# Two cross-attention stages: value products singly behind each pair of transposed score tiles, or two back to back behind each second pair

**Profiler page.** How to read it: one execution, slowest core, us unless ns; L and a number is a source line. 1 busy time by engine, 2 the same in 40 slices (tenths; PEclk the granted TensorE clock), 3 DMA queues, 4 the chain that set the end, 5 groups by cost and what they waited for, 6 DMA issues and landing times. The chain is left out here.

```text
span 4979.3 us, 106974 instructions
## 1 busy us (share of the span) xinstructions
PE 4290.5 (86%) x42180; PEld 2412.1 (48%) x42180; DVE 3300.7 (66%) x5428; ACT 2849.0 (57%) x5320; POOL 329.0 (7%) x1217
## 2 busy tenths in 40 slices
PE   3769888898888887999956899999999957997999
PEld 1523333333333336888844233333333324666998
DVE  6567777777777745555554888888887857764222
ACT  3636666666666662333335577777776742443554
POOL 3000000000000000000000000000000001220000
PEclk9979999999999987999978899999999978996999
DMA  5943222322322211000039223222222203111000
GB/s 174 277 91 49 48 45 47 58 45 46 52 45 46 50 18 51 1 0 0 0 97 287 46 43 55 49 43 51 47 49 43 49 28 120 45 42 48 1 0 17
DMA packets 276097, 286.78 MB, mean 58 GB/s; under 512 B 31236, under 2 KB 216280, under 8 KB 274776
## 3 DMA queue, kind: packets, MB, share of 16 engines
q1 hardware_dynamic: 275672, 280.86, 25.2%
HBM read 172.05 MB, written 107.52 MB: 56 GB/s over the span
## 5 line engine op out<-in xcount | busy, mean ns | idle before, releaser
L868 ACT ACTIVATE arenaA<-psum 128x512 f32<-128x512 f32 (+2 forms) x3840 | 2067.6, 582 | 993.4 <-PE psum L764 746.7
L899 DVE TENSOR_REDUCE mp<-psum 128x1 f32<-128x802 f32 x2048 | 1974.5, 988 | 523.3 <-PE psum L720 495.6
L764 PE MATMUL psum<-arenaA,kst 51*128 51x256 bf16 (+1 forms) x6656 | 1155.5, 280 | 259.9 <-ACT arenaA L868 248.1
L720 PE MATMUL psum<-kst,arenaA 48*128 48x401 bf16 x4096 | 1068.2, 347 | 53.8 <-DMA kss<-ks_d 22.7
L764 PEld LDWEIGHTS psum<-arenaA,kst 51*128 51x128 bf16 (+1 forms) x6656 | 370.9, 96 | 1195.0 <-ACT arenaA L868 1034.6
L785 PE MATMUL psum<-arenaA,arenaB 128*32 128x256 f32 x13312 | 939.4, 398 | 0.0
L1292 PEld LDWEIGHTS psum<-arenaA,arenaB 128*128 128x128 f32 x4096 | 536.9, 191 | 45.6 <-ACT arenaB L1351 1.6
L1292 PE MATMUL psum<-arenaA,arenaB 128*128 (+1 forms) x4096 | 540.6, 275 | 0.9 <-ACT arenaB L1351 0.8
L785 PEld LDWEIGHTS psum<-arenaA,arenaB 128*32 128x32 f32 x13312 | 348.1, 111 | 386.4 <-issue 191.4
L903 DVE TENSOR_REDUCE mps<-psum 128x3 f32<-128x384 f32 x512 | 280.9, 558 | 178.2 <-PE psum L732 168.6
L1346 ACT ACTIVATE arenaB<-psum,stat 128x512 f32<-128x512 f32 x256 | 176.4, 689 | 358.4 <-PE psum L1301 358.4
(11 more groups left out here) (171 smaller groups left out, 4523.3 us busy)
## 6 DMA issues: line engine op xcount, KB each, us to landing
kx_d<-arenaB SPq DMA_DIRECT2D x96, 400.2 KB
kst<-kx_d SPq DMA_DIRECT2D x256, 150.1 KB
kst<-kx_d SPq DMA_DIRECT2D x256, 100.1 KB
vx_d<-arenaB SPq DMA_DIRECT2D x32, 768.0 KB
arenaB<-vx_d SPq DMA_DIRECT2D x32, 768.0 KB
arenaB<-in_ctxT SPq DMA_DIRECT2D x32, 400.2 KB, 5.4
kst<-kx_d SPq DMA_DIRECT2D x256, 50.0 KB
qs_d<-arenaB SPq DMA_DIRECT2D x48, 256.0 KB, 3.5
```

The costliest lines, as they stand in the source:

```text
L720: last = pe.matmul(psum[:, bk + m, 0:SC], qst[rows, g, hp, qt * P:(qt + 1) * P], kst[rows, g, hp, k0:k0 + SC], start=True, stop=True)
L764: last = pe.matmul(ps[:, hp, :], kst[rows, g, hp, t * P:t * P + m], qst[rows, g, hp, :], start=True, stop=True)
L868: act.activation(p_ring[0:m, grp % 4, 2 * e:2 * e + 2, 0:n], psum[0:m, 4 + idx_c % 2, 0:2 * n].rearrange("p (j q) -> p j q", j=2), ACT.Exp ...
L899: dve.tensor_reduce(mp[:, g % 2, half, qt, je:je + 1], psum[:, bk:bk + 2, 0:SC], AX.XY, ALU.max, negate=True)\
```

**Starting point.**

| | before |
|---|---|
| median of 3 runs | 5005.19 us |
| the profiled execution, its own time | 4981.43 us |
| its span in the trace | 4979.3 us |
| busy PE / DVE / ACT / POOL, share of the span | 86% / 66% / 57% / 7% |
| mean granted TensorE clock | 0.935 of full speed |
| stretch 300 to 1690 us (stage `a`): PE, DVE, ACT busy | 1244.45, 1056.88, 938.91 us; clock 0.97 |
| stretch 2800 to 3200 us (in stage `c`): PE, DVE, ACT busy | 366.81, 324.87, 289.82 us; clock 0.98 |

**Task.**

```python
TC, CC, H, D = 1601, 64, 16, 8
x = x + L0_xattn(layernorm(x), ctx)      # self (256 keys, causal) + cross (1601 keys)
x = x + L0_ffn(layernorm(x))
x = x + L1_xattn(layernorm(x), ctx, ctx) # cross (1601 keys)
x = x + L1_ffn(x)                        # self (256 keys) and experts

def attention(q, k, v):                  # of each head
    att = einsum('bhqd,bhkd->bhqk', q, k) * scale
    return einsum('bhqk,bhkd->bhqd', softmax(att, axis=-1), v)
```

**Change tried.**

`timeline` places the value products elsewhere. Before, two PV stood behind each second pair of T tiles (behind tiles 5, 9, 13, ...); now one stands behind each pair from tile 3 on. Every product is still computed once, and the last one of a group still stands behind the first pair of the next. For the stage with self attention alone the new rule gives the same order as the old.

```diff
                 if i == 1 and not (first and g == 0):
                     ev += [("PVL",), ("OE",)]
-                if c.cross and i % 4 == 1 and i > 2:
-                    ev += [("PV", i // 2 - 2), ("PV", i // 2 - 1)]
-                elif not c.cross and i == 3:
-                    ev.append(("PV", 0))
+                if i % 2 == 1 and i > 2:
+                    ev.append(("PV", i // 2 - 1))
```

**Predicted.** No engine is full in the cross stages: TensorE, ScalarE and VectorE take turns. 832 pairs saving 0.15 to 0.26 us give 125 to 216 us; 145 us off 5005 gives 4860 us, 8 times in 10 between 4745 and 4985.

**Outcome.** Faster: a run takes 6.2% less time than it did.

The changed kernel took 4690.8 us (median of four runs, 4683.1 to 4716.6) against 5002.47 us for the kernel before. The ratio is 0.9385, with a 95% interval of 0.9343 to 0.9428, so about 310 us are gone (5002.47 us is the median of four runs, 5005.19 us that of the first three). The profiled execution has a span of 4693.3 us against 4979.3 us: 286 us less.

What follows compares the result with a forecast made beforehand.

Steps and rivals of the forecast that it cites:

- Direction and place: Both cross stages: ScalarE's waits behind two back-to-back products shrink, the rest unchanged; faster by over 0.5%: chance 0.76.
- the gap shrinks to about 0.35 us, but comes twice in four tiles: Cross stages, ScalarE behind value products: 0.70 us of gaps in four tiles in place of 0.85, so 0.15 us saved.
- The discount for VectorE: Cross stages: VectorE's uneven feeding eats some of the 125 to 216 us gain, so 145 us was taken.
- The way to the other side: Cross stages: 832 more TensorE switches draining 0.2 us each, 166 us minus 70 gained, about 5100 us; slower: chance 0.12.

**Why the prediction was right in its mechanism and too small in its size.**

**The main cause.** The gain of 310 us comes from shorter stretches in which TensorE makes no T tile. Two value products back to back held it for 1.00 us, longer than the exponentials that ScalarE had in hand, and ScalarE stood still for 0.85 us; one product holds it for 0.57 us, and the gap is 0.31 us in the mean of the first cross stage and 0.24 us in the second. At the full clock a group fell from 23.50 to 21.43 us in the first cross stage and from 19.33 to 17.40 us in the second, 256 us over 64 groups each. With three back to back the groups grew to 23.80 and 19.79 us. With the old order kept and the products cut to half their length, so that a pair held TensorE for 0.57 us too, the groups took 21.2 and 17.0 us; that also takes work off TensorE, while the change takes none off and gains nearly as much. With VectorE's large reductions cut to 0.29 us the old order gained 28 us only, so VectorE was not what held it up.

**Direction and place: right.** The forecast said that ScalarE's waits behind the double blocks would shrink and that only the two cross stages would move. 280 of the 286 us between the spans lie there.

**Size: wrong.** The forecast was 4860 us with a range from 4745 us; the time was 4690.8 us. The step that failed is "the gap shrinks to about 0.35 us, but comes twice in four tiles", 0.70 us in place of 0.85. Measured are gaps of 0.31 and 0.24 us in the mean of the two stages, so 0.61 and 0.48 us in four tiles, in place of 0.97 and 0.82 us: the one gap of 0.85 us that was read was short for the first stage, and the new gap was put too long. The 0.35 us stand for a block shorter by half and for as many exponentials in hand at its start as in the old order, 0.58 us. But there four T tiles stand between two blocks, and with two banks the last two of them are made only once the exponentials of the first two are done. With products singly only two tiles stand between them, TensorE's idle time before T matmuls fell from 259.9 to 5.2 us, and at the usual block 0.80 us (first stage) or 0.84 us (second) of exponentials are in hand. 0.84 us cover all but 0.15 us of the 1.00 us from the start of the block to the next exponential. It is the two tiles and not the short block that brings this: with shortened products in the old order the 1.00 us were the same, but 0.58 us were in hand as before, TensorE still waited before T matmuls (5.6 us in 66), and the gap was 0.43 us in the mean of the second stage. At full clock the saving is 0.31 us for each former pair of products (4.00 us in 13 pairs), where the forecast gave 0.15 to 0.26.

**The discount for VectorE: right in kind.** The forecast took 145 us out of 125 to 216, because VectorE's uneven feeding would eat some of the gain. With reductions cut from 0.99 to 0.29 us the old order gained 28 us (0.7%) and the new order about 70 us, so the load did eat some 40 us of the gain. All but 1 us of it lies in the first stage, where a group costs 0.71 us more with the load in the new order and 0.06 us in the old; in the second it costs under 0.1 us in both. This is not why the forecast was too small.

**The way to the other side: there, but small.** The forecast feared 0.2 us for each further switch between T tiles and products. Two single products hold TensorE for 1.14 us against 1.00 for two back to back, so a further switch costs 0.14 us, 116 us of TensorE's time over 832 pairs. The Trainium skill, TensorEngine Tiling (Array Packing), Key Properties, says that changing the tiling mode drains TensorE. The trace agrees in that a further change costs these 0.14 us; what they are made of it does not show. They did not make the kernel slower: TensorE had been idle for 293 us in the two stages of the old order.

**Not foreseen: the clock.** It has little part in the measured gain: the cross stages had a granted clock of 0.96 and 0.96 before and 0.98 and 0.95 after, and what the groups at full clock leave of the 280 us, 24 us, bounds it. But it decides how orders that differ little compare. Single products put one pair of tiles later ran at 21.81 and 17.72 us a group at full clock, and still the kernel took 5059.13 us, at a mean clock of 0.864 against 0.939.

**Open.** What makes the clock stay up in the changed kernel and fall in its neighbours was not found. What sets the last idle 0.15 to 0.5 us of ScalarE in the second cross stage wasn't isolated either: TensorE is busy for 99% of it, but the new order with shortened products, which was to show it, was at the low clock there throughout. In the first stage those shortened products took a group from 21.43 to 20.13 us.

**What to carry to other kernels.**

Where one engine feeds another through two buffers, its other work should come in pieces shorter than what the consumer has in hand; each piece that is longer opens a gap. Price the new order with the buffers as full as they will be in it, not as they are in the old trace: here 0.84 us in hand in place of 0.58. And when orders on TensorE are compared, compare the length of a repeated piece at one granted clock beside the whole time; here an order that cost 45 us at full clock came out 370 us slower, and the rest went with the clock.

**What the runs showed of the hardware.**

Less work on TensorE went with a slower kernel. With the value products of the cross stages at half their length the granted clock fell from 0.939 to 0.753 in the new order and from 0.935 to 0.672 in the old one, and the times rose from 4690.8 and 5003.68 us to 5245.74 and 5645.16 us, although TensorE's busy share was 92% in both, where it is 91% in the new order and 86% in the old with full products. The Trainium skill, TensorE: Matmul & The Clock Gate, Part 1, says that activity is what releases the clock from its lower level. The two levels are in these traces. But TensorE can have an instruction running nearly all the time and stay at the lower one: with shortened products in the old order it was busy for 1423.22 of 1430 us in the second cross stage, at 1.2 GHz throughout:

```profile
3110.00:4540.00 1430.00, 1423.22 (x10789) 524.88 (x10790) 913.24 (x1150) 859.12 (x1506) 77.81 (x336) 0.50 0.21 37
```

And with the same instructions in another order, single products one pair of tiles later, the clock was 0.864 where the changed kernel had 0.939.

At the low clock a group of the second cross stage takes 30.0 us against 17.4, a factor of 1.72. An exponential of 512 columns (597 ns) and a large reduction (990 ns) took no longer in the run with shortened products in the old order, which was at the low clock for most of its time. So it is TensorE's part of the chain that stretches. If that part takes twice as long at the low clock, it is 12.6 of the 17.4 us, an estimate.
